# Twelve last attention steps in half steps, the first pass's residual inside the loop, and value products of two tiles every second step

## What was changed

Three buffers for the exponentials stand in place of two. In the loop the value products are issued for both tiles of a group at once, in even steps; odd steps have none. The sums of squared keys and their transposes move from steps 1 and 2 to 2 and 3, and the second halves of the context's split by one step. In the last twelve steps (`TAIL`), the scores of heads 0, 1 and of heads 2, 3 each wait only for their own exponentials, and value products come one tile per step. The transposes, scaling and addition of the first pass's `att` move into stage 60 (`BACK_STAGE`), the first half of the layer norm's statistics into stage 61. After the loop only the second pass's four pieces are left, and the norm of tile 0 stands behind its first piece.

```diff
-        probs = [... for b in range(2)]
+        probs = [... for b in range(3)]
+        PROBS_AT = (0, 1, 2, 0, 1, 0, 2, 1)
+        TAIL = (STAGES - 2) * STEPS + 4
+        BACK_STAGE = STAGES - 4
+        def back_bank(q, t):
+            return ps[:, OUTS + t % 2 if q == 0 else 2 + t, :]
 ...
 # VectorE, after the loop
-            for k in range(2 * TT):
-                ... (scale, add; after piece (1, 0) ln_tile(0))
-            ln_low(0, 1, xb_hl, FRONT_LN2)
-            ln_tile(1, 1, x1, norm_b, FRONT_LN2)
+            residual(1, 0)
+            dve.wait_ge(back_free, TT + 1)
+            ln_tile(0, 1, x1, norm_b, FRONT_LN2)
+            residual(1, 1)
             ln_low(0, 1, xb_hl, FRONT_LN2)
+            dve.wait_ge(back_free, TT + 2)
             ln_tile(1, 1, x1, norm_b, FRONT_LN2)
+            residual(1, 2)
+            residual(1, 3)
 ...
 # ScalarE, in a step
-                    act.wait_ge(scores_ready, n + 1)
-                    at_least(act, pv_done, n - 1)
-                    at_least(act, probs_summed, n - 1)
+                    if k is None:
+                        act.wait_ge(scores_ready, n + 1)
+                        at_least(act, pv_done, s * GP + (u + 1) // 2 - 1)
+                        at_least(act, probs_summed, n - 1)
+                    else:
+                        ...
+                        act.wait_ge(probs_summed, n - 2)
                     for j in range(QUAD):
+                        if k is not None and j % 2 == 0:
+                            ...
+                            act.wait_ge(scores_ready, TAIL + 2 * k + j // 2 + 1)
 ...
 # VectorE, in a step
-                    if u == 1 and there(s, 1):
+                    if u == 2 and there(s, 1):
                         sums_copy(s + 1, 1 - b)
-                    if u == 2 and there(s, 1):
+                    if u == 3 and there(s, 1):
                         key_norms(s + 1, 1 - b)
-                    if u in (5, 6) and there(s, 3):
-                        ctx_lo(s + 3, 1 - b, u - 5)
+                    if u in (5, 7) and there(s, 3):
+                        ctx_lo(s + 3, 1 - b, u // 2 - 2)
+                    if isinstance(s, int) and s == BACK_STAGE and u % 2 == 1:
+                        residual(0, u // 2)
+                    if isinstance(s, int) and s == BACK_STAGE + 1 and u % 2 == 1:
+                        first_stats(u // 2)
 ...
 # TensorE
+            def times_values(s, b, g, divided=0, tiles=range(MT)):
+                ...
+                if isinstance(s, int) and s == BACK_STAGE:
+                    pe.wait_ge(back_free, g + 1)
+                for t in tiles:
+                    for j in range(QUAD):
+                        ... (the same product, of tile t)
+                last.then_inc(pv_done if t == MT - 1 else pv_half, 1)
 ...
-                    at_least(pe, probs_ready, QUAD * n)
-                    ... (scores of four heads)
-                    if u >= 1:
-                        times_values(s, b, u - 1, divided)
+                    for heads in (range(0, 2), range(2, QUAD)) if in_tail else (range(QUAD),):
+                        at_least(pe, probs_ready, QUAD * n - QUAD + heads[-1] + 1)
+                        ... (scores of these heads)
+                    if in_tail:
+                        ... times_values(s0, b0, g0, ..., (u % 2,))
+                    elif u % 2 == 0 and u >= 2:
+                        times_values(s, b, u // 2 - 1, divided)
+                    elif u == 0 and not (p == 0 and first_of_pass(s)):
+                        times_values(s - 1, 1 - b, GP - 1, ...)
+                    if isinstance(s, int) and s == BACK_STAGE and u % 2 == 1:
+                        pe.wait_ge(outs_added, s * GP + u // 2 - 1)
+                        turn_back(0, u // 2)
```

More of the change, by code:

```diff
@@ L83, in build_perceiver @@
         rs_key = [region(141.25 + 0.125 * b, 0.125).rearrange("p (t h) -> p t h", h=HP) for b in range(2)]
-        probs = [region(142 + 8 * b, 8).rearrange("p (j n) -> p j n", n=N) for b in range(2)]
+        probs = [region(142 + 8 * b, 8).rearrange("p (j n) -> p j n", n=N) for b in range(3)]
         prob_sum = region(172, 32)
@@ L130, in build_perceiver @@
         ones = sb("ones", [P, DH1], F32)
-        bn = sb("bn", [P, 2, 6], F32)
+        bn = sb("bn", [P, TT, 2, 6], F32)
         mv = sb("mv", [P, TT, 2], F32)
@@ L186, in build_perceiver @@
         x_again = sem("x_again")
+        pv_half = sem("pv_half")
+        back_ready = sem("back_ready")
+        back_scaled = sem("back_scaled")
+        back_free = sem("back_free")
+        back_stats = sem("back_stats")
         sa_scores = sem("sa_scores")
@@ L242, in build_perceiver @@
         FRONT_LN1 = 0
-        FRONT_BACK = FRONT_LN1 + 2 * TT
-        FRONT_LN2 = FRONT_BACK + 2 * TT
+        FRONT_LN2 = FRONT_LN1 + 2 * TT
         FRONT_LN3 = FRONT_LN2 + 2 * TT
@@ L314, in denominators_due, with tail_step, probs_of @@
             return None
+        TAIL = (STAGES - 2) * STEPS + 4
+        BACK_STAGE = STAGES - 4
+        def tail_step(s, u):
+            return s * STEPS + u - TAIL if isinstance(s, int) and s * STEPS + u >= TAIL else None
+        def probs_of(s, u):
+            k = tail_step(s, u)
+            return probs[PROBS_AT[u] if k is None else (k + 1) % 3]
+        def back_bank(q, t):
+            return ps[:, OUTS + t % 2 if q == 0 else 2 + t, :]
         def group_den(g):
@@ L375, in self_attention_and_ffn_sp @@
                 if j == W_SA + DC + 2:
-                    sp.wait_ge(front_ready, FRONT_LN2)
+                    sp.wait_ge(back_ready, 2 * TT)
                 load_w(j)
@@ L410, in self_attention_and_ffn_pool @@
         def self_attention_and_ffn_pool(pool):
-            pool.wait_ge(pv_done, STAGES * STEPS)
+            pool.wait_ge(pv_done, STAGES * GP)
             pool.wait_ge(probs_summed, STAGES * STEPS)
@@ L519, in self_attention_and_ffn_act, with self_attention_and_ffn_dve @@
                 gate_up(long)
-        def self_attention_and_ffn_dve(dve, step, split_w, ln_tile, ln_low):
-            dve.wait_ge(x_again, 16)
-            dve.wait_ge(den_inverted, PASSES * GP)
-            for k in range(2 * TT):
[L526 to L536, removed]
+        def self_attention_and_ffn_dve(dve, step, split_w, ln_tile, ln_low, residual):
+            residual(1, 0)
+            dve.wait_ge(back_free, TT + 1)
+            ln_tile(0, 1, x1, norm_b, FRONT_LN2)
+            residual(1, 1)
             ln_low(0, 1, xb_hl, FRONT_LN2)
+            dve.wait_ge(back_free, TT + 2)
             ln_tile(1, 1, x1, norm_b, FRONT_LN2)
+            residual(1, 2)
+            residual(1, 3)
+            dve.wait_ge(back_free, 2 * TT)
             for n in range(2 * DC):
+                if n % 2 == 0 and n // 2 + 1 < TT:
+                    ln_low(n // 2 + 1, 1, xb_hl, FRONT_LN2)
                 if n % 2 == 0 and n // 2 + 2 < TT:
                     ln_tile(n // 2 + 2, 1, x1, norm_b, FRONT_LN2)
-                if n % 2 == 0 and n // 2 + 1 < TT:
-                    ln_low(n // 2 + 1, 1, xb_hl, FRONT_LN2)
                 if n < 2 * TT:
@@ L647, in self_attention_and_ffn_pe @@
         def self_attention_and_ffn_pe(pe, transpose_tokens, split_product):
[L648 to L657, removed]
             transpose_tokens(0, FRONT_LN2, norm_b, 1)
@@ L681, in self_attention_and_ffn_pe @@
                 if n % 2 == 0 and n // 2 + 1 < TT:
+                    if n == 0:
+                        pe.wait_ge(back_free, TT + 2)
                     transpose_tokens(n // 2 + 1, FRONT_LN2, norm_b, 1)
@@ L984, in stage @@
                     if u in (2, 4) and there(s, 1):
-                        at_least(act, pv_done, s * STEPS)
+                        at_least(act, pv_done, s * GP)
                         value_copy(s + 1, 1 - b, u // 2 - 1)
@@ L991, in stage @@
                     g, t = group_of(u)
-                    act.wait_ge(scores_ready, n + 1)
-                    at_least(act, pv_done, n - 1)
-                    at_least(act, probs_summed, n - 1)
+                    k = tail_step(s, u)
+                    if k is None:
[3 more added lines that the diff above has]
+                    else:
+                        if (n - 3) % MT == 0:
+                            act.wait_ge(pv_half, (n - 3 - (TAIL - MT)) // MT + 1)
+                        else:
+                            act.wait_ge(pv_done, (n - 3) // MT + 1)
+                        act.wait_ge(probs_summed, n - 2)
                     for j in range(QUAD):
                         head = QUAD * g + j
-                        nc.scalar.activation(probs[u % 2][:, j], ps[:, SCORES + j, :], ACT.Exp,
+                        if k is not None and j % 2 == 0:
+                            if j == 2 and u % 2 == 1 and (due := denominators_due(s, u - 1, p)):
+                                denominators_out(*due)
+                            act.wait_ge(scores_ready, TAIL + 2 * k + j // 2 + 1)
```

(133 more changed lines are left out.)

## What the kernel has to compute

```python
x = x + xattn(_layernorm(x), ctx_2048, Wq, Wk, Wv)   # x (1, 512, 1024), ctx_2048 (1, 8192, 1024)
x = x + attn(_layernorm(x), Wqkv, Wproj)
x = x + ffn(_layernorm(x), wq_gate, s_gate, wq_up, s_up, wq_down, s_down)

# xattn: q, k, v of 32 heads of 32 columns
q = _rmsnorm(q)
k = _rmsnorm(k)
scores = jnp.einsum('bhnd,bhmd->bhnm', q, k) * scale
attn = jax.nn.softmax(scores, axis=-1)
out = jnp.einsum('bhnm,bhmd->bhnd', attn, v)
```

## The kernel as it stood

| what | value |
| --- | --- |
| median of 3 runs | 2931.2 us |
| the profiled execution's own time | 2931.32 us |
| its span | 2929.5 us |
| TensorE busy (PE) | 2868.9 us, 98% |
| VectorE busy (DVE) | 2039.9 us, 70% |
| ScalarE busy (ACT) | 1834.4 us, 63% |
| projections, L1257 on PE | 11072 instructions, 1821.1 us |
| scores, L1407 on PE | 6144 instructions, 422.9 us |
| value products, L1311 on PE | 4096 instructions, 545.7 us |
| exponentials, L997 on ACT | 2048 instructions, 1239.4 us |
| granted TensorE clock, mean | 0.997 |

### Its profile

The page is one execution under the profiler, slowest core; times in us unless marked ns, Lnnn a source line. Parts: engine busy times, 40 slices in busy tenths (PEclk is TensorE's granted clock), DMA queues, the critical chain, the costliest instruction groups (busy, mean ns, idle before and its releaser), DMA issues. The chain is left out here.

```text
span 2929.5 us, 56646 instructions
## 1 busy us (share of the span) xinstructions
PE 2868.9 (98%) x22849; PEld 1344.7 (46%) x22849; DVE 2039.9 (70%) x2470; ACT 1834.4 (63%) x3012; POOL 27.9 (1%) x38
## 2 busy tenths in 40 slices
PE   8999999999999999999999999999999978998999
PEld 4544444444444444444444444444444424444444
DVE  7677777777777777777777777777777777366641
ACT  5676666666666666677666666666666663363640
POOL 0000000000000000000000000000000000000110
PEclk9999999999999999999999999999999999999999
DMA  4200000000000000121000000000000003202640
GB/s 181 94 30 29 29 29 29 29 29 29 29 29 29 29 29 30 44 66 66 29 29 29 29 29 29 29 29 29 29 29 29 30 1 108 87 1 75 228 143 30
DMA packets 29563, 139.19 MB, mean 48 GB/s; under 512 B 3488, under 2 KB 3488, under 8 KB 21280
## 3 DMA queue, kind: packets, MB, share of 16 engines
q1 hardware_dynamic: 29472, 137.92, 13.5%
HBM read 135.81 MB, written 2.10 MB: 47 GB/s over the span
## 5 line engine op out<-in xcount | busy, mean ns | idle before, releaser
L1257 PE MATMUL ps<-arena 128*128 128x256 f16 (+1 forms) x11072 | 1821.1, 320 | 8.1 <-DVE arena L1067 4.5
L997 ACT ACTIVATE arena<-ps,arena 128x512 f32<-128x512 f32 x2048 | 1239.4, 688 | 460.3 <-PE ps L1407 447.7
L1257 PEld LDWEIGHTS ps<-arena 128*128 128x128 f16 x11072 | 1044.0, 98 | 926.8 <-issue 347.8
L1226 DVE TENSOR_TENSOR arena<-arena 128x2048 f32<-128x2048 f32 x504 | 1154.3, 2290 | 301.1 <-ACT arena L997 301.1
L1311 PE MATMUL ps<-arena 128*32 128x512 f32 x4096 | 545.7, 605 | 2.3 <-DVE rden L1192 1.4
L1407 PE MATMUL ps<-arena 32*128 32x512 f16 x6144 | 422.9, 378 | 13.1 <-ACT arena L997 13.1
L1185 DVE TENSOR_TENSOR arena<-ps,arena 128x512 f32<-128x512 f32 x248 | 171.5, 691 | 196.1 <-PE ps L1311 196.1
L1407 PEld LDWEIGHTS ps<-arena 32*128 32x128 f16 x6144 | 113.1, 93 | 238.5 <-issue 158.5
L881 ACT ACTIVATE arena<-ps 128x512 f32<-128x512 f32 x128 | 76.4, 597 | 185.2 <-PE ps L1257 185.2
L1311 PEld LDWEIGHTS ps<-arena 128*32 128x32 f32 x4096 | 80.9, 108 | 219.8 <-issue 191.4
L1049 DVE SCALAR_TENSOR_TENSOR arena<-arena 128x1024 f16<-128x1024 f32 x128 | 155.5, 1217 | 7.2 <-ACT arena L875 7.2
(11 more groups left out here) (95 smaller groups left out, 837.8 us busy)
## 6 DMA issues: line engine op xcount, KB each, us to landing
arena<-in_ctx_t SPq DMA_DIRECT2D x64, 1024.0 KB, 4.8
arena<-in_wqkv_t SPq DMA_DIRECT2D x24, 512.0 KB, 4.2
arena<-in_wg_t SPq DMA_DIRECT2D x22, 512.0 KB, 3.5
arena<-in_wu_t SPq DMA_DIRECT2D x22, 512.0 KB, 4.7
arena<-in_wd_t SPq DMA_DIRECT2D x22, 512.0 KB, 4.8
arena<-in_wkv_t SPq DMA_DIRECT2D x16, 512.0 KB, 12.2
arena<-in_wq_t SPq DMA_DIRECT2D x8, 512.0 KB, 10.5
arena<-in_wproj_t SPq DMA_DIRECT2D x8, 512.0 KB, 3.4
```

The source lines that it names most:

```text
L997: nc.scalar.activation(probs[u % 2][:, j], ps[:, SCORES + j, :], ACT.Exp, scale=rs_key[b][:, t, head:head + 1]).then_inc(probs_ready, 1)
L1226: ins = nc.vector.tensor_tensor(acc, acc, p_flat, ALU.add)
L1257: return nc.tensor.matmul(dst, left[a](d), right[b_](d), start=(i == 0), stop=last_item)
```

## Expected

The prediction took TensorE as the limit in the loop. It summed 27 (pairing) + 9 (last twelve steps) + 8 (behind the loop) - 6 (stage 60) = 38 us saved, giving 2894 us, with 2880 to 2918 holding it 8 times in 10.

## Timing with the edit

Change in run time: -1.4%.

The changed kernel takes 2891.4 us, the median of 4 runs (2889.74 to 2893.85), against 2932.64 us (2931.02 to 2934.96) for the kernel before, now also the median of 4 runs. The ratio is 0.9859, with a 95% interval from 0.9842 to 0.9877: about 41 us, or 1.4%, faster. The two profiled executions differ by 37.5 us of span. The profiled execution of the changed kernel was the longest of its four (2893.85 us, mean granted clock 0.996; the shortest two took 2889.7 and 2889.9 us at 0.998), that of the kernel before was among its shortest (2931.32 us), so 37.5 us understates the gain.

The account below looks back on a forecast made before the run.

Parts of the forecast that it names:

- the main cause: Loop, TensorE: pairing two tiles' value products saves one change of product form (about 0.12 us) in two steps, about 27 us.
- The danger named: Odd loop steps: exponentials late by say 0.3 us in each of 250, costing 75 us, about 2968 us; slower over 0.2%: 0.08.
- the spare 0.09 us: Odd loop steps: scores and exponentials chain takes 3.36 us within a 3.45 us step, so no wait was expected.
- the 0.11 us forecast: Loop, two steps with one pair of value products: from 8.90 to about 8.79 us.
- The last twelve steps: End of the loop: half steps bring a step from 3.36 to 2.6 us, about 9 us saved in all.
- The stretch behind the loop: Last exponential to first projection: four pieces of 1.33 us and half of tile 0's statistics leave, about 8 us less.
- 6 us more in stage 60: Stage 60: four blocks of transposes, 0.65 us each, and value products waiting some 0.8 us each for pieces just turned.
- the sum: Whole kernel: 27 + 9 + 8 - 6 = 38 us saved.

## Afterwards

### Why the prediction was right

Forecast were 2894 us and 38 us saved; measured are 2891.4 us, 41 us by the medians and 37.5 us between the two profiles. The direction, the size and the main cause held; some of the terms came out right because two errors cancelled, as told below.

**The main cause of the result is that TensorE changes its form of product once less in two steps.** The loop had no gaps before (TensorE busy 2189.25 of 2189.39 us), so only shorter work on TensorE could help. The forecast took 0.12 us for a change of form, from value products that started their successor after 0.88 us when it had the same form and after 1.00 us when not, and came to 27 us for some 250 pairs. Measured were 29.8 us in the first 60 stages, 240 pairs: 0.12 us each, of which some 0.9 us in all is work only moved on. With the pairing alone undone the kernel took 2921.75 us, 30 us more, and its stage went from 35.95 back to 36.41 us. With the two tiles kept in the same step, but apart among the projections, with no wait and no instruction more, it took 2954.25 us, some 64 us more: 0.25 us for two further changes. So it is the change of form that costs, not the wait or the head of a step. Nor is it the change from f32 to f16: value products followed by f32 transposes, another form of the same type, started them after 0.99 us. The Trainium skill, TensorEngine Tiling (Array Packing), section Tiling Modes, under its key properties, says that changing the tiling mode drains TensorE. It gives no time for it; the runs here agree that a change costs, at 0.11 to 0.14 us each, and don't show the draining itself.

**Odd steps without value products.** The danger named was that four exponentials don't come in time when a step shrinks to 3.45 us. They come, but the spare 0.09 us that was reckoned is not there: in step 5 they start 1.02 us behind the scores' start, where the forecast had taken the 0.88 us of steps with value products behind the scores, and they end 0.05 us before the next scores. In step 7 the next scores come 2.80 us behind the projections' start (1568.31 to 1571.11) instead of 2.73 us. That is 0.07 us a stage, some 4 us in 60 stages; whether it is a wait for the exponentials the rows don't say. It was covered by luck: two steps with one pair of value products save 0.13 us (8.96 to 8.83 us), a little more than the 0.11 us forecast.

**The last twelve steps.** Forecast were 2.6 us for a step and 9 us in all; measured were 2.59 us for a plain step and 8.2 us in all (42.4 to 34.2 us). What the forecast didn't see is that the pairing needs the half steps here: with pairs and whole steps the twelve steps took 47.3 us, at a granted clock of 0.86, and the kernel 2905.06 us. Beside the pairing the half steps are worth 14 us, not 8.

**The stretch behind the loop, and stage 60.** Forecast were 8 us less behind the loop and 6 us more in stage 60, into which the first pass's residual (transposes, scaling, addition) moved; measured were 7.4 us less and 5.7 us more. The 6 us came out by luck: the transposes cost 0.43 us each and not 0.65, the waits for the piece just turned 1.0 us and not 0.8. With the first pass's residual put back behind the loop the kernel took 2890.52 us, the same. From the last exponential to the first projection that kernel took 21.4 us (2378.29 to 2399.66), the changed one 15.5 us, the one before 23.0 us. So of the 7.4 us, 5.8 come from the moved residual and are paid in the loop, and 1.6 from the new order behind the loop, which puts the norm of tile 0 ahead of more of the pieces. Only these 1.6 us are a gain.

**What was left out of the sum.** Self-attention, which the change doesn't touch, lasted 109.1 us in the profile instead of 106.4 us. The granted clock there was 0.95 instead of 0.98, and a block of 11 products took 3.85 instead of 2.54 us, after the same wait of 1.62 us in both. With 0.7 us in the first projections that is 3.4 us, which is nearly all that lies between the 37.5 us of the profiles and the 41 us of the medians. It need not come from the change. The four executions of the changed kernel took 2889.7 and 2889.9 us at a mean granted clock of 0.998, and 2892.9 and 2893.9 us at 0.997 and 0.996, the last being the profiled one; those of the kernel before spread just as far, and its profiled one was near the shortest. The profiles of the four variants of the changed kernel have the long form too (from the 312 projection products ahead to the end of self-attention 177.4 to 178.5 us, against 177.3 us with the change and 174.6 us before), but there is only one profile of the kernel before. What brings the clock down there stays open.

### What to carry to other kernels

On a TensorE without gaps, count the changes between forms of product (rows by columns of the tiles) as well as the products: each cost 0.11 to 0.14 us here, and two blocks of one form next to each other save it. But pairing work makes the steps uneven, so check that the short step still covers what runs beside it, and look at the stretches where TensorE has nothing else to do: there the granted clock fell to 0.86 with the uneven load. Moving work into a full loop gains nothing when it is TensorE's own work or makes TensorE wait: 5.7 us left one side and came back on the other.

### What the runs showed of the hardware

TensorE's granted clock fell in a stretch in which it was 68% busy (32.62 of 48 us, clock 0.86) with gaps of 2.5 us in every second step, and stayed at 1.00 in one in which it was 59% busy (24.91 of 42.40 us) with gaps of 1.5 us in every step. The 68% hold products made longer by the lower clock itself. The same value products took 1.92 us at the full level and 3.36 us mostly at the lower one (granted clock 0.55). The fall doesn't follow every such gap: after the same 2.53 us a pair took 1.92 us two steps later than one that took 2.66 us. What decides was not tried.

Half as many score products don't take half the time: six (two heads) took 0.75 us to the next start, as twelve (four heads) did.

The exponentials, 2.42 us for four, start 0.88 us behind the scores when value products follow the scores (step 6) or projections of 512 columns (step 1), 1.01 us when transposes follow (step 3), and 1.01 to 1.02 us when small key products follow (steps 7 and 5). In step 0 they start 1.03 us behind although value products follow; there ScalarE also waits for the keys' norms. Why it is released later was not tried.
